# A graph-attention kernel: masks made in the layer-2 stage, and a projection with operands in two half-precision parts

## The edit

Four adjacency buffers take the place of two. The mask of the next graph is made in slots 31 to 38, not 9 to 20, in three pieces (left of the diagonal block, right of it, and the block itself with the identity joined in by a maximum), so GpSimd's step falls away; layer 2 reads the mask of its own graph, so `mask2` and its DMA fall away. The ELU result and W2 are each split into a high and a low half-precision part, and `project2` multiplies three pairs of parts in the place of one fp32 product.

```diff
-        adj_t = [sb(f"adj{k}", [P, N], I32) for k in range(2)]
+        adj_t = [sb(f"adj{k}", [P, N], I32) for k in range(AR)]
...
             def mask_slot(i, s):
-                return s + 1 if first(i, 0) else L_PROJ1[s]
+                return s + 1 if first(i, 0) else S1 - 1 + s
...
-                            sp.dma_start(mask2[:], mask[:, par, :, :]).then_inc(mask_copied, 16)
                         if nxt and L == 0 and not first(i, 0):
-                            for s in range(2):
+                            for s in range(AR):
                                 load_adj(i + 1, s, i)
                             for n in range(XR):
                                 load_x(i + 1, n, i)
...
+                block = slice(n * P, (n + 1) * P)
                     for c in range(FC):
-                        last = nc.tensor.matmul(proj2_bank(i, n)[:, 0:V2W], hT[:, c, n * P:(n + 1) * P], w2[:, c, :],
-                                                start=(c == 0), stop=(c == FC - 1))
+                        for k, (h_part, w_part) in enumerate(((0, 1), (0, 0), (1, 0))):
+                            last = nc.tensor.matmul(proj2_bank(i, n)[:, 0:V2W], hTs[:, c, h_part, block], w2s[:, c, w_part, :],
+                                                    start=(c == 0 and k == 0), stop=(c == FC - 1 and k == 2))
...
+                def high_part_h(i, g):
+                    q, part = g * GB // T, g % (T // GB)
+                    act.wait_ge(h_ready, i * GROUPS + g + 1)
+                    if g == 0 and not first(i, 1):
+                        act.wait_ge(proj2_done, i * T)
+                    nc.scalar.mul(hTs[:, q, 0, part * GB * P:(part + 1) * GB * P], z[:], HSCALE).then_inc(h_high, 1)
...
-                def add_own_edges(b, par, s):
-
-                    hold(pool, mask_compared, b * T + s + 1)
-                    own = mask[:, par, s, s * P:(s + 1) * P].bitcast(mybir.dt.int8)
-                    nc.gpsimd.affine_select(out=own, in_=own, compare_op=ALU.not_equal, fill=1.0, base=0,
-                                            pattern=[[-1, P]], channel_multiplier=1).then_inc(mask_ready, 1)
...
                 def make_mask(b, par, s):
-                    nc.vector.tensor_scalar(mask[:, par, s, :], adj_t[s % 2][:], 0.0, None, ALU.is_gt).then_inc(mask_compared, 1)
+                    own = slice(s * P, (s + 1) * P)
+                    for cols in (slice(0, s * P), slice((s + 1) * P, N)):
+                        if cols.start < cols.stop:
+                            nc.vector.tensor_scalar(mask[:, par, s, cols], adj_t[s % AR][:, cols], 0.0, None, ALU.is_gt)
+                    nc.vector.scalar_tensor_tensor(out=mask[:, par, s, own], in0=adj_t[s % AR][:, own], scalar=0.0, in1=ident[:],
+                                                   op0=ALU.is_gt, op1=ALU.max).then_inc(mask_compared, 1)
...
                 def weights2(i, par, s):
-                                                   in1=mask2[:, s, :], op0=ALU.max, op1=ALU.mult).then_inc(p2_ready, 1)
+                                                   in1=mask[:, 1 - par, s, :], op0=ALU.max, op1=ALU.mult).then_inc(p2_ready, 1)
...
                 def elu(i, g):
+                    if split:
+                        nc.vector.scalar_tensor_tensor(out=z[:], in0=e[:], scalar=-1.0, in1=z[:],
+                                                       op0=ALU.add, op1=ALU.max).then_inc(h_ready, 1)
+                        return
...
+                def low_part_h(i, g):
+                    q, part = g * GB // T, g % (T // GB)
+                    cols = slice(part * GB * P, (part + 1) * GB * P)
+                    dve.wait_ge(h_high, i * GROUPS + g + 1)
+                    nc.vector.scalar_tensor_tensor(out=hTs[:, q, 1, cols], in0=z[:], scalar=HSCALE, in1=hTs[:, q, 0, cols],
+                                                   op0=ALU.mult, op1=ALU.subtract).then_inc(hT_ready, 1)
...
                 def fold2():
+                    if split:
+                        nc.vector.tensor_scalar(w2s[:, :, 0, :], w, W2SCALE, None, ALU.mult).then_inc(w2_high, 1)
+                        for k, op in enumerate((ALU.max, ALU.min)):
+                            nc.vector.tensor_reduce(parameters[:, k, 1:2], bias1[:], AX.X, op).then_inc(parameters_taken, 1)
+                            nc.vector.tensor_reduce(parameters[:, k, 2:3], w.rearrange("p c v -> p (c v)"), AX.X,
+                                                    op).then_inc(parameters_taken, 1)
+                        dve.wait_ge(w2_high, 1)
+                        nc.vector.scalar_tensor_tensor(out=w2s[:, :, 1, :], in0=w, scalar=W2SCALE, in1=w2s[:, :, 0, :],
+                                                       op0=ALU.mult, op1=ALU.subtract).then_inc(w2_high, 1)
+                        dve.wait_ge(w2_high, 2)
```

More of the change, by code:

```diff
@@ L27 @@
 W1SCALE = 1024.0
+HSCALE = 128.0
+W2SCALE = 1024.0
 SPLIT_PARAMETER = 60.0
@@ L30 @@
 XR = 4
+AR = 4
 UNITS = 5
@@ L90, in build_gat @@
         halfpow = sb("halfpow", [P, 1])
-        adj_t = [sb(f"adj{k}", [P, N], I32) for k in range(2)]
+        adj_t = [sb(f"adj{k}", [P, N], I32) for k in range(AR)]
         mask = sb("mask", [P, 2, T, N], U8)
-        mask2 = sb("mask2", [P, T, N], U8)
         p = sb("p", [P, 2, T, N])
@@ L105, in build_gat @@
         xTs = xT[:].rearrange("p b c n -> p (b c n)").bitcast(F16).rearrange("p (b k c n) -> p b k c n", b=2, k=2, c=KC)
+        hTs = hT[:].rearrange("p h n -> p (h n)").bitcast(F16).rearrange("p (h k n) -> p h k n", h=H, k=2)
+        w2s = w2[:].rearrange("p c v -> p (c v)").bitcast(F16).rearrange("p (c k v) -> p c k v", c=FC, k=2)
+        w2_whole = raw2[:].rearrange("p t v -> p (t v)")[:, 3 * D:3 * D + FC * V2W].rearrange("p (c v) -> p c v", c=FC)
         w1_whole = hT[:].rearrange("p h n -> p (h n)")[:, 0:KC * (HF + NA)].rearrange("p (c n) -> p c n", c=KC)
@@ L148, in build_gat @@
         holds = sb("holds", [P, 1])
-        within = sb("within", [P, 9])
-        parameters = sb("parameters", [P, 3])
+        within = sb("within", [P, 13])
+        parameters = sb("parameters", [P, 2, 3])
+        x_most = sb("x_most", [P, 1])
         x_squares = sb("x_squares", [P, D], F16)
@@ L173, in one_pass @@
             w2_ready = sem("w2_ready")
-            adj_loaded = [sem(f"adj_loaded{k}") for k in range(2)]
+            w2_high = sem("w2_high")
+            h_high = sem("h_high")
+            h_ready = sem("h_ready")
+            parameters_taken = sem("parameters_taken")
+            parameters_turned = sem("parameters_turned")
+            adj_loaded = [sem(f"adj_loaded{k}") for k in range(AR)]
             x_loaded = [sem(f"x_loaded{k}") for k in range(XR)]
@@ L178, in one_pass @@
             mask_compared = sem("mask_compared")
-            mask_ready = sem("mask_ready")
             p1_ready = sem("p1_ready")
@@ L199, in one_pass @@
             x_norms_ready = sem("x_norms_ready")
-            parameters_taken = sem("parameters_taken")
-            parameters_turned = sem("parameters_turned")
             proj2_done = sem("proj2_done")
@@ L217, in one_pass @@
             G1_loaded = [sem(f"G1_loaded{q}") for q in range(2)]
-            mask_copied = sem("mask_copied")
             v1_scaled = sem("v1_scaled")
@@ L265, in one_pass @@
             unit1 = 1.0 / (XSCALE * W1SCALE) if split else 1.0
+            unit2 = 1.0 / (HSCALE * W2SCALE) if split else 1.0
             def has(i):
@@ L353, in load_adj @@
                 def load_adj(b, s, i):
-                    if not first(i, 0) or s >= 2:
-                        hold(sp, mask_compared, b * T + s - 1)
-                    sp.dma_start(adj_t[s % 2][:], adj[b, s * P:(s + 1) * P, :]).then_inc(adj_loaded[s % 2], 16)
+                    if not first(i, 0) or s >= AR:
+                        hold(sp, mask_compared, b * T + s - AR + 1)
+                    sp.dma_start(adj_t[s % AR][:], adj[b, s * P:(s + 1) * P, :]).then_inc(adj_loaded[s % AR], 16)
                 def load_G1(b, q):
@@ L410, in body @@
                             load_residual(i - 1, L - L_P2 - 3, i)
-                        for s in range(2, T):
-                            if nxt and L == mask_slot(i, s - 2):
+                        for s in range(AR, T):
+                            if nxt and L == mask_slot(i, s - AR):
                                 load_adj(i + 1, s, i)
@@ L438, in start @@
                         sp.dma_start(dst, src).then_inc(params1_loaded, 16)
-                    for s in range(2):
+                    for s in range(AR):
                         load_adj(0, s, -1)
-                    if split:
[L442 to L448, removed]
+                    for dst, src in (
+                        ((w2_whole if split else w2[:])[:, :, 0:D], W2.rearrange("(c p) n -> p c n", p=P)),
+                        (att2[:, 0:D], att_src2.rearrange("h f -> (h f)").partition_broadcast(P)),
```

(72 more changed lines are left out.)

1 line of the change is left out of this document (removed).

## The computation

```python
def gat_layer(x, mask, W, a_src, a_dst, bias, concat):
    xl = (x @ W).reshape(B, N, H, F)
    asrc = jnp.einsum('bnhf,hf->bnh', xl, a_src)
    adst = jnp.einsum('bnhf,hf->bnh', xl, a_dst)
    e = jax.nn.leaky_relu(asrc[:, :, None, :] + adst[:, None, :, :], NEG_SLOPE)
    e = jnp.where(mask[..., None], e, NEG_INF)
    attn = jax.nn.softmax(e, axis=1)
    out = jnp.einsum('bsdh,bshf->bdhf', attn, xl)
...
mask = (adj > 0) | jnp.eye(N, dtype=bool)[None]
h = jax.nn.elu(gat_layer(x, mask, W1, att_src1, att_dst1, b1, concat=True))
h = gat_layer(h, mask, W2, att_src2, att_dst2, b2, concat=False)
...
x = _layernorm(x + h)
```

## Baseline

| what | before |
| --- | --- |
| time, median of 3 runs | 921.66 us (921.13 to 928.19) |
| profiled execution, its own time | 921.86 us |
| profiled execution, its span | 920.1 us |
| TensorE busy | 795.0 us (86%) |
| VectorE busy | 697.7 us (76%) |
| ScalarE busy | 574.0 us (62%) |
| GpSimd busy | 236.2 us (26%) |
| mask copies by DMA | 8, of 1024 KB each |

### One profiled run, no edit

The page is one execution under the profiler, slowest core; times in us unless marked ns, Lnnn a source line. Parts: engine busy times, 40 slices in busy tenths (PEclk is TensorE's granted clock), DMA queues, the critical chain, the costliest instruction groups (busy, mean ns, idle before and its releaser), DMA issues.

```text
span 920.1 us, 24734 instructions
## 1 busy us (share of the span) xinstructions
PE 795.0 (86%) x9409; PEld 727.0 (79%) x9409; DVE 697.7 (76%) x1445; ACT 574.0 (62%) x1809; POOL 236.2 (26%) x327
## 2 busy tenths in 40 slices
PE   1537996999989999899989999899989999999491
PEld 1427885989888988899878988889888988988370
DVE  3469746988787977889777977889687977992471
ACT  1854868686748765686748765686758675653301
POOL 0000300130532225130522226130533225102333
PEclk9959999999999999999999999999999999999786
DMA  6314311533144131622144131633144132301211
GB/s 189 127 46 156 122 59 56 180 113 101 46 150 156 36 110 59 229 89 105 41 151 156 36 110 59 202 115 105 41 150 157 36 110 63 96 16 43 76 47 56
DMA packets 46736, 91.91 MB, mean 100 GB/s; under 512 B 5712, under 2 KB 32016, under 8 KB 45584
## 3 DMA queue, kind: packets, MB, share of 16 engines
q1 hardware_dynamic: 46608, 90.23, 29.7%
HBM read 73.27 MB, written 8.55 MB: 89 GB/s over the span
## 4 chain that ended last, share of the span: by engine, by line
PE 59%; ACT 11%; DVE 9%; issue 9%; DMA 5%; POOL 5%; SPq 1%; POOLq 0%; ACTq 0%; DVEq 0%
PE acc L552 12%; PE acc L553 12%; PE acc L554 12%; PE proj_ps L518 10%; DVE p L898 5%; DMA x_t<-in_x_dram 4%; PE proj_ps L494 4%; PE misc_ps L494 3%; PE htr_ps L502 3%; POOL rstd L841 2%; ACT raw L723 2%; PE xtr_ps L468 2%; POOL rstd L839 1%; ACT z L665 1%; POOL rstd L843 1%
## 5 line engine op out<-in xcount | busy, mean ns | idle before, releaser
L552 PE MATMUL acc<-v,p 128*128 128x129 f16 (+1 forms) x2560 | 508.5, 233 | 19.4 <-DVE p L898 18.4
L553 PE MATMUL acc<-v,p 128*128 128x129 f16 (+1 forms) x2560 | 507.7, 231 | 0.0
L554 PE MATMUL acc<-v,p 128*128 128x129 f16 (+1 forms) x2560 | 507.7, 232 | 0.0
L898 DVE SCALAR_TENSOR_TENSOR p<-G,ug,mask 128x1024 f32<-128x1024 f32 x256 | 326.4, 1278 | 8.1 <-DMA G<-g_rows 8.1
L552 PEld LDWEIGHTS acc<-v,p 128*128 128x128 f16 x2560 | 253.9, 99 | 28.3 <-issue 20.0
L553 PEld LDWEIGHTS acc<-v,p 128*128 128x128 f16 x2560 | 252.8, 99 | 14.9
L554 PEld LDWEIGHTS acc<-v,p 128*128 128x128 f16 x2560 | 251.1, 98 | 7.5
L850 POOL TENSOR_SCALAR_AFFINE_SELECT mask<-mask 128x128 int8<-128x128 int8 x64 | 71.7, 1120 | 351.2 <-DVE mask L891 351.1
L654 ACT ACTIVATE z<-acc,rden 128x128 f32<-128x128 f32 x256 | 91.4, 365 | 69.1 <-DVE rden L911 67.2
L518 PE MATMUL proj_ps<-w,hT 128*128 128x258 f32 x480 | 115.2, 382 | 8.1 <-ACT raw L770 6.7
L518 PEld LDWEIGHTS proj_ps<-w,hT 128*128 128x128 f32 x480 | 86.6, 190 | 21.8 <-ACT raw L770 7.7
(11 more groups left out here) (111 smaller groups left out, 1062.3 us busy)
## 6 DMA issues: line engine op xcount, KB each, us to landing
adj<-in_adj_dram SPq DMA_DIRECT2D x64, 512.0 KB, 4.4
G<-g_rows SPq DMA_DIRECT2D x40, 512.0 KB, 4.4
x_t<-in_x_dram SPq DMA_DIRECT2D x64, 128.0 KB, 4.3
mask<-mask SPq DMA_DIRECT2D x8, 1024.0 KB, 6.4
y<-in_x_dram SPq DMA_DIRECT2D x64, 128.0 KB, 2.4
out_dram<-y SPq DMA_DIRECT2D x64, 128.0 KB, 1.7
hT<-in_L_gnn_W_dram SPq DMA_DIRECT2D x2, 256.0 KB, 3.2
w<-in_L_gnn_W_dram SPq DMA_DIRECT2D x1, 512.0 KB, 7.4
```

The costliest lines, as they stand in the source:

```text
L552: nc.tensor.matmul(dst, p_hi, v_lo, start=(s == 0), stop=False)
L553: nc.tensor.matmul(dst, p_hi, v_hi, start=False, stop=False)
L554: return nc.tensor.matmul(dst, p_lo, v_hi, start=False, stop=(s == T - 1))
L898: nc.vector.scalar_tensor_tensor(out=p[:, (par + u) % 2, s, :], in0=G1[:, u % 2, :], scalar=ug1[:, par, 0, s * H + u:s * H + u + 1], in1=m ...
```

## On the chip

The kernel now needs 6.4% more time.

The changed kernel takes 981.54 us (median of 4 runs, 976.93 to 982.69) against 923.58 us (median of 4) for the kernel before: 1.064 times as long, 95% interval 1.060 to 1.068, 58 us lost.

What follows compares the result with a forecast made beforehand. TensorE and VectorE were taken to limit the kernel in turns, layer 2 no longer quite by TensorE. The terms, -17 + 10 + 4 + 2 + 21 - 4, gave +16 us at most, cut to +9: 931 us, range 904 to 946.

Steps and rivals of the forecast that it cites:

- the likelier side: Whole kernel: slower by over 1% was given 0.44, faster by over 1% 0.32, within 1% 0.24.
- A projection block becomes cheaper by 0.43 us on TensorE: Second projection: twelve half-precision passes take 1.32 us instead of 1.75; 27 us over 64 blocks if TensorE stayed the limit.
- Layer 2 therefore gains 2.4 us per graph: Layer 2: VectorE goes to about 34.5 us against TensorE's 32.6; gain 2.4 us per batch, -17 in the sum.
- The full end of layer 1 loses about 1.5 us per graph: Last part of layer 1, both engines full: four low parts less a mask or two add 1.5 us per batch.
- The x tiles land 2.5 to 5 us later and TensorE loses 3 us in each of seven graphs: Next batch's x tiles, issued behind four adjacency tiles instead of two: about 3 us more TensorE idle per batch, +21.
- part of the stall should hide: Closing step of the sum: some of the x-tile stall is hidden, so +16 us at most becomes +9 us.
- The masks moved into layer 2 are a load on VectorE, about 0.95 us each: Layer 2: eight masks of 0.68 us, about 0.95 us each in three pieces, move there onto VectorE.
- The second weights' extra reductions cost 4 us once: Second weights: their extra reductions add some 4 us, once in the run.
- The opening gains 4 us: Start of the kernel: adjacency tiles loaded ahead gain about 4 us.
- The last graph loses 2 us more than it gains: Last batch: it loses about 2 us more than it gains, +2 in the sum.
- strongest way to the other side: x arrives about when it did and layer 2 stays bound by TensorE, keeping most of the 27 us: 900 us.

## Review

### Why the prediction was wrong

Forecast was 931 us with a range of 904 to 946; measured were 981.54 us. Slower was the likelier side in the forecast; the size was wrong by a factor of more than six (+9 us forecast from 922, +58 measured). The slots below are timed by the start of VectorE's reciprocal in them, counted from slot 0 of the graph.

**The main cause.** The change put work ahead of what TensorE waits for, in two lists that each run in order. With VectorE's low parts of the ELU result left out from graph 1 on, and all else kept, the kernel takes 953.91 us: 27.6 of the 58 us. With the x loads issued ahead of the four adjacency loads, and nothing else changed, it takes 954.07 us: 27.5 us less, of which about 15 are the change's own. Between slots 7 and 8, where TensorE takes the first x tile, graphs 2 to 6 lose 15.5 us by the change; with the x loads first they lie 11.6 us ahead of the kernel before, which waited for x too. A third share is graph 0, which loses 14.1 us, 9.8 of them in a stretch at half clock. Leaving out the low parts with the x loads first was not run; with the x loads first and one low part per graph moved, at the same work, the kernel takes 943.08 us.

- *A projection block becomes cheaper by 0.43 us on TensorE.* Right: 1.34 us instead of 1.75 on the chain at full clock.
- *Layer 2 therefore gains 2.4 us per graph.* This step failed most: in its place slots 31 to 36 lose 4.3 us per graph and 2.8 come back behind them, a loss of 1.5. The forecast compared sums of busy time, VectorE's 34.5 against TensorE's 32.6 us; with VectorE's as the length the gain would have been 36 - 34.5 = 1.5 us, so its 2.4 doesn't follow from its own terms. What it left out is the order. The new low part is a link in a chain (ELU on VectorE, high part on ScalarE, low part on VectorE, first projection block), and in VectorE's list the next graph's weights stand inside that chain and two masks ahead of it. TensorE waits 2.82 us for it and then runs partly at half clock: granted was 0.62 in the 3.7 us behind that wait, and the block took 2.00 us. With only the projection changed, moving that one low part ahead of the weights gave 27.4 us back at the same work, and slots 31 to 40 then gained the 2.4 us. In the whole change the same move gave 9.7 us, and slots 31 to 40 gained 0.6 us.
- *The full end of layer 1 loses about 1.5 us per graph.* Right mechanism, too small: slots 24 to 31 lose 2.7 us. The forecast took a mask or two off there, but the first two masks of the new place stand in VectorE's list ahead of the end of slot 31. With only the masks changed these slots lose 1.5 us, with only the projection changed 1.2, for two low parts, and with those low parts left out nothing.
- *The x tiles land 2.5 to 5 us later and TensorE loses 3 us in each of seven graphs.* Right in mechanism and in size per graph, wrong in number: x on the chain went from 7.28 to 9.15 us, and 3.1 us per graph are lost between slots 7 and 8, but in five graphs, 15.5 us instead of 21. Idle time is only part of that, as TensorE's waits for x grew by 12.7 us (17.0 to 29.7); behind those five waits the granted clock over 3.5 us was 0.50 to 0.61, against 0.55 to 1.00 in the kernel before. So the 7 us that the forecast took off because "part of the stall should hide" came out nearly right, by luck. That the order of the loads is the reason is shown by the exchange, which took TensorE's waits for x from 29.7 to 3.6 us. The Trainium skill, "DMA: Bandwidth & Descriptors", section "Queues, rings and completion order", says that each DMA engine takes the descriptors of a queue in ring order; the trace agrees, with x landing after 9.15 us behind 2 MB of adjacency tiles and after 7.28 behind 1 MB.
- *The masks moved into layer 2 are a load on VectorE, about 0.95 us each.* A mask there takes about 0.8 us (0.58 + 0.20 on the chain), and what it costs depends on the blocks beside it. With the masks changed alone, in fp32, slots 31 to 40 are 0.8 us shorter than before. With the projection in half-precision parts and the low part moved ahead, adding the masks makes these slots 1.75 us longer, and TensorE's waits for low parts grow from 3.7 to 12.9 us in all.
- *The second weights' extra reductions cost 4 us once.* Right in size: in graph 0 slot 7 starts 16.95 us behind slot 0, not 12.69. Of these 4.3 us the reductions take 2.4 and the making of W2's two parts, which the forecast didn't name, 1.9. But graph 0 loses 14.1 us in all, 9.8 of it in slots 31 to 40. With no layer 2 beside the projection there, the first block waits 4.13 us, and TensorE is at a granted clock of 0.50 from 140.1 to 174.2 us: all eight blocks take 2.74 to 2.79 us, against 1.91 to 2.01 in fp32. The forecast had no term for it.
- *The opening gains 4 us.* Wrong: slot 0 of graph 0 comes at 69.8 us instead of 70.6.
- *The last graph loses 2 us more than it gains.* Nearly right: 3.4 us are lost from its slot 0 on.

The sum of the starts of graphs shows where the 60.8 us between the two profiled spans lie: -0.8 up to graph 0, +14.1 in graph 0, +44.2 in graphs 1 to 6, +3.4 from graph 7 on. In graphs 1 to 6 it is 14.9 us between slots 7 and 8, 16.5 in slots 24 to 31, 6.2 in slots 31 to 40 and 6.6 elsewhere. The forecast's strongest way to the other side, x tiles arriving as before and layer 2 staying bound by TensorE, came nowhere near: x came later and TensorE waited in layer 2.

What stays open: why the low parts cost 46.6 us beside the old masks and 27.6 beside the new ones was read from the lists (the wait for G was 2.59 us in the one and 0.39 in the other, and two masks stand ahead in the other), not tested by itself. What the exchange of the loads is worth in the kernel before, where TensorE waits 17.0 us for x, was not run. How much of each loss is the wait and how much the clock behind it was not separated.

### What to carry to other kernels

When an engine works through a list in order, price a new instruction by what stands ahead of it and by who waits behind it, not by its busy time: with the projection changed alone, one 0.69 us instruction per graph in the wrong place cost 27.4 us over eight graphs, and in the whole change, where VectorE was late for other reasons too, 9.7. Moving two loops of DMA issues past each other was worth 27.5 us, some 12 of them at a wait that was there before the change. When a change makes buffers deeper, look at what the extra prefetch now stands in front of. And a cheaper TensorE block is worth its saving only if TensorE isn't made to wait ahead of it, since the wait can cost the clock as well. A load that is free beside dear blocks need not be free beside cheaper ones, as the masks showed.

### What the runs showed of the hardware

**The half clock can outweigh what half precision saves.** In graph 0 with the projection changed alone TensorE idles 4.92 us ahead of its first block; the granted clock over the following blocks (behind the us: busy time of PE, PEld, DVE, ACT and POOL, then the clock):

```profile
150.50:153.00 2.50, 2.50 (x13) 1.64 (x11) 1.00 (x2) 1.44 (x4) 0.00 (x0) 0.50 0.00 0
153.00:157.00 4.00, 3.04 (x14) 1.64 (x12) 0.89 (x1) 3.63 (x10) 0.00 (x0) 0.50 0.00 0
157.00:160.00 3.00, 1.51 (x8) 1.06 (x9) 2.19 (x3) 2.26 (x8) 0.00 (x0) 0.50 0.00 0
160.00:165.00 5.00, 3.86 (x18) 2.21 (x16) 3.71 (x6) 3.98 (x13) 0.00 (x0) 0.50 0.01 3
```

It was not granted more in any of these stretches, and five blocks ran at 2.74 to 2.79 us before the sixth took 1.50. In the kernel before TensorE waited 1.29 us at the same place, and its clock stayed at 1.00 through that stage.

**The length of one wait doesn't settle the clock behind it.** In the kernel before, a wait of 2.88 us for x was followed by a granted clock of 1.00 over 3.5 us, and one of 2.22 us, a graph earlier, by 0.59.

**Three pieces of a mask cost VectorE 0.2 us more than one:** 0.58 + 0.20 us on the chain against 0.60 us from the start of the old mask to the start of the next instruction.
